# Attention inside a four-layer kernel: where the row of maxima stands in the DMA queue, and a ring without memsets

## The diff under test

The row of maxima goes from partitions 96 to 98 to partitions 72 to 74, right behind the 72 product rows, so the contraction has 75 rows. The memsets of the ring buffers go away; the rows of ones come by one DMA for each buffer from a small tile of ones. In the loop of SyncE the second half's maxima (`rows(i, 1)`) are issued ahead of the loads of the unit two ahead, `mirror(1)` goes out ahead of the loop, and in the latent attention the loads of unit 1 are issued ahead of the first row of maxima. The wait for the front's use of ring buffers 1 and 2 moves from GpSimd to SyncE.

```diff
-    MROW = 96
+    MROW = ROWS
...
+        ones = k.sb(f"{tag}_ones", [3, SEQ], BF16, ctx)
...
                     if i < RING and p == 0:
-                        sp.wait_ge(q_cleared[i], 1)
-                        sp.wait_ge(k_cleared[i], 2)
+                        front.before_ring(sp, i)
+                        sp.wait_ge(ones_set, 1)
+                        sp.dma_start(ka[i][MROW:KROWS, :, :], ones[:, :].unsqueeze(1).to_broadcast([3, nk, SEQ]))\
+                            .then_inc(ones_in[i], 16)
...
                 front.sync_first(sp, load_part)
                 mirror(0)
-                rows(0, 0)
                 if first_of[1 - units[0][1]] == 1:
+                    rows(0, 0)
                     front.sync_second(sp)
                     load(1)
+                    mirror(1)
                 else:
                     load(1)
+                    mirror(1)
+                    rows(0, 0)
                     front.sync_second(sp)
                 for i in range(UNITS):
-                    if i + 1 < UNITS:
+                    if 0 < i < UNITS - 1:
                         mirror(i + 1)
+                    rows(i, 1)
                     if i + 2 < UNITS:
                         load(i + 2)
-                    rows(i, 1)
                     if i + 1 < UNITS:
                         rows(i + 1, 0)
...
-                def clear(i):
-                    nc.gpsimd.memset(ka[i][64:MROW, :, :], 0.0).then_inc(k_cleared[i], 1)
-                    pool.wait_ge(k_cleared[i], 1)
-                    nc.gpsimd.memset(ka[i][MROW:KROWS, :, :], 1.0).then_inc(k_cleared[i], 1)
-                    pool.wait_ge(k_cleared[i], 2)
-                    nc.gpsimd.memset(qa[i][64:KROWS, :, :], 0.0).then_inc(q_cleared[i], 1)
-                    pool.wait_ge(q_cleared[i], 1)
-
-                clear(0)
+                nc.gpsimd.memset(ones[:, :], 1.0).then_inc(ones_set, 1)
+                pool.wait_ge(ones_set, 1)
                 front.gpsimd_first(pool)
...
-                front.before_ring(pool, 1)
-                clear(1)
                 front.gpsimd_second(pool)
-                front.before_ring(pool, 2)
-                clear(2)
...
                     if s == 0:
                         pe.wait_ge(mrow_sent[0], 48 * (i + 1))
+                        if i < RING:
+                            pe.wait_ge(ones_in[i], 16)
...
-    def before_ring(self, pool, slot):
-
-        for p in range(3):
-            pool.wait_ge(self.sent[2 - slot][p], 32)
+    def before_ring(self, sp, slot):
+
+        for p in range(3 if slot else 0):
+            sp.wait_ge(self.sent[2 - slot][p], 32)
```

More of the change, by code:

```diff
@@ L319, in attention @@
         loaded = [k.sem(f"{tag}_loaded{i}") for i in range(2)]
-        mirrored = k.sem(f"{tag}_mirrored")
+        mirrored = [k.sem(f"{tag}_mirrored{i}") for i in range(2)]
         const_ready = k.sem(f"{tag}_const")
-        q_cleared = [k.sem(f"{tag}_q_cleared{i}") for i in range(RING)]
-        k_cleared = [k.sem(f"{tag}_k_cleared{i}") for i in range(RING)]
+        ones_set = k.sem(f"{tag}_ones_set")
+        ones_in = [k.sem(f"{tag}_ones_in{i}") for i in range(RING)]
         max_scored = k.sem(f"{tag}_max_scored")
@@ L389, in mirror @@
                         sp.wait_ge(max_taken, NM * (i - 1))
-                    sp.dma_start(qu[i % 2][64:128, :, :], qa[i % RING][0:64, :, :]).then_inc(mirrored, 16)
-                    sp.dma_start(ku[i % 2][64:128, :, :], ka[i % RING][0:64, :, BLK:SEQ]).then_inc(mirrored, 16)
+                    sp.dma_start(qu[i % 2][64:128, :, :], qa[i % RING][0:64, :, :]).then_inc(mirrored[i % 2], 16)
+                    sp.dma_start(ku[i % 2][64:128, :, :], ka[i % RING][0:64, :, BLK:SEQ]).then_inc(mirrored[i % 2], 16)
                 front.sync_first(sp, load_part)
                 mirror(0)
-                rows(0, 0)
                 if first_of[1 - units[0][1]] == 1:
+                    rows(0, 0)
                     front.sync_second(sp)
                     load(1)
+                    mirror(1)
                 else:
                     load(1)
+                    mirror(1)
+                    rows(0, 0)
                     front.sync_second(sp)
                 for i in range(UNITS):
-                    if i + 1 < UNITS:
+                    if 0 < i < UNITS - 1:
                         mirror(i + 1)
+                    rows(i, 1)
                     if i + 2 < UNITS:
                         load(i + 2)
-                    rows(i, 1)
                     if i + 1 < UNITS:
@@ L446, in max_unit @@
                     if n == 0:
-                        pe.wait_ge(mirrored, 32 * (i + 1))
+                        pe.wait_ge(mirrored[i % 2], 32 * (i // 2 + 1))
                     pe.wait_ge(max_taken, NM * i + max(n - 1, 0))
```

## The computation

```python
# first attention: 2 batches, 1024 tokens, 16 heads of 8, 4 heads of keys and values, not causal
scores = jnp.einsum('bhqd,bhkd->bhqk', q, k) / jnp.sqrt(jnp.float32(hd))
attn = jax.nn.softmax(scores, axis=-1)
attn = jnp.einsum('bhqk,bhkd->bhqd', attn, v)
...
# latent attention: the same tokens, 16 heads of 8, causal, keys of 16 heads
attn = jnp.where(causal_mask[None, None], -jnp.inf, attn)
attn = jax.nn.softmax(attn, axis=-1)
```

## The kernel as it stood

| what | value |
|---|---|
| time, median of 3 runs | 2193.99 us |
| time of the profiled execution | 2187.75 us |
| span of its trace | 2186.0 us |
| PE busy | 1787.0 us, 82% |
| DVE busy | 1546.9 us, 71% |
| ACT busy | 1390.4 us, 64% |
| POOL busy | 724.1 us, 33% |
| L488 matmul (second pass), both attentions | 276.5 us, 896 matmuls |
| L508 matmul (products with v), both attentions | 275.3 us, 3584 matmuls |
| L651 reduction (maxima), both attentions | 501.4 us, 512 reductions |
| L603 exponential, both attentions | 446.1 us, 896 activations |

### One profiled run, no edit

The page is one execution under the profiler, slowest core; times in us unless marked ns, Lnnn a source line. Parts: engine busy times, 40 slices in busy tenths (PEclk is TensorE's granted clock), DMA queues, the critical chain, the costliest instruction groups (busy, mean ns, idle before and its releaser), DMA issues. The chain is left out here.

```text
span 2186.0 us, 31618 instructions
## 1 busy us (share of the span) xinstructions
PE 1787.0 (82%) x10317; PEld 731.9 (33%) x10320; DVE 1546.9 (71%) x1536; ACT 1390.4 (64%) x2915; POOL 724.1 (33%) x400
## 2 busy tenths in 40 slices
PE   6899999986876676666766599688999977999985
PEld 1233333333333333333333234234333434333331
DVE  5788888825999999999999644646555624564563
ACT  2377777767999999999999233244445544344432
POOL 2100000002999999899999601300000000000000
PEclk8699999998787887878788799779888986999996
DMA  4211111003655666565565202223222000000000
GB/s 153 57 26 26 26 26 37 2 1 118 208 205 204 205 202 199 188 202 201 201 201 173 78 0 65 66 46 51 37 38 45 10 17 0 0 0 0 0 7 13
DMA packets 57823, 182.30 MB, mean 83 GB/s; under 512 B 8469, under 2 KB 11824, under 8 KB 56176
## 3 DMA queue, kind: packets, MB, share of 16 engines
q1 hardware_dynamic: 57424, 180.37, 27.4%
q10 hardware_dynamic: 288, 0.45, 0.1%
HBM read 160.60 MB, written 7.21 MB: 77 GB/s over the span
## 5 line engine op out<-in xcount | busy, mean ns | idle before, releaser
L603 ACT ACTIVATE attn_probs<-banks 128x512 f32<-128x512 f32 (+3 forms) x896 | 446.1, 550 | 298.9 <-PE banks L488 185.9
L651 DVE TENSOR_REDUCE attn_mx<-banks 128x1 f32<-128x1024 f32 (+7 forms) x512 | 501.4, 989 | 187.5 <-PE banks L460 130.7
L1725 POOL TENSOR_TENSOR hc<-st,ct 128x1024 f32<-128x1024 f32 x256 | 598.3, 2363 | 46.8 <-DVE st L1683 46.8
L1683 DVE TENSOR_TENSOR_SCAN st<-da,banks 128x1024 f32<-128x1024 f32 x256 | 566.7, 2269 | 19.6 <-DVE banks L1675 13.4
L1648 ACT ACTIVATE ut<-b_turned,x_now 128x128 f32<-128x128 f32 x1280 | 389.6, 387 | 3.2 <-PE banks L1541 1.5
L488 PE MATMUL banks<-attn_qa,attn_ka 99*128 99x512 bf16 (+3 forms) x896 | 276.5, 378 | 22.5 <-DMA attn_qa<-attn_mrow 20.5
L1640 ACT ACTIVATE da<-dt,a_now 128x1024 f32<-128x1024 f32 x256 | 284.1, 1136 | 10.6 <-DVE st L1683 8.9
L1541 PE MATMUL banks<-mats,ut 128*128 128x128 f32 x1280 | 233.5, 327 | 60.0 <-DVE st L1683 40.5
L508 PE MATMUL banks<-attn_probs,attn_vst 128*32 128x256 f32 (+3 forms) x3584 | 275.3, 378 | 4.1 <-ACT attn_osb L594 3.8
L1564 PE MATMUL banks<-hc,onecol 128*32 128x512 f32 x1024 | 179.3, 780 | 100.0 <-POOL onecol L1716 91.5
L1541 PEld LDWEIGHTS banks<-mats,ut 128*128 128x128 f32 x1280 | 182.7, 163 | 173.3 <-ACT ut L1648 102.6
(11 more groups left out here) (417 smaller groups left out, 1827.8 us busy)
## 6 DMA issues: line engine op xcount, KB each, us to landing
dt<-dt_rows SPq DMA_DIRECT2D x256, 512.0 KB, 4.2
attn_qa<-q_lin SPq DMA_DIRECT2D x144, 64.0 KB
attn_qu<-attn_qa SPq DMA_DIRECT2D x16, 512.0 KB, 4.2
attn_ka<-k_lin SPq DMA_DIRECT2D x72, 64.0 KB
moe_w<-in_moe_w SPq DMA_DIRECT2D x2, 2048.0 KB, 10.4
mats<-in_mats SPq DMA_DIRECT2D x1, 2876.5 KB, 15.1
attn_ku<-attn_ka SPq DMA_DIRECT2D x8, 256.0 KB, 5.0
q_lin<-qparts SPq DMA_DIRECT2D x6, 256.0 KB
```

The source lines that it names most:

```text
L603: nc.scalar.activation(probs[s % 4][:, jj, c0:BLK], scores_exp[jj][:, c0:BLK], ACT.Exp, scale=scale).then_inc(probs_ready, 1)
L651: nc.vector.reduce_max(mx[:, qt, j:j + 1], scores_max[n % 2][:, 0:w], AX.X)\
L1683: nc.vector.tensor_tensor_scan(st[n % 4][:, :], da[n % 4][:, :], pair[:, :, :].rearrange("p h t -> p (h t)"), 0.0, ALU.mult, ALU.add).then ...
L1725: nc.gpsimd.tensor_tensor(hc[n % 8][:, :], st[n % 4][:, :], ct[:, b * SEQ:(b + 1) * SEQ], ALU.mult)\
```

## On the chip

Faster: a run takes 2.5% less time than it did.

| | before | after |
|---|---|---|
| time, median | 2196.19 us (4 runs, 2191.32 to 2202.33) | 2142.49 us (4 runs, 2139.24 to 2143.30) |
| profiled execution, its span | 2187.75 us, 2186.0 us | 2139.24 us, 2137.5 us |

The ratio is 0.9746, with a 95% interval of 0.9723 to 0.9770. In a second comparison, on another occasion, the changed kernel took 2137.81 us beside 2188.98 us of before, ratio 0.9767 (0.9737 to 0.9798). One of the ten runs in experiment 2, at 2201.50 us, was in a slower state of the chip and does not enter its ratio.

What follows compares the result with a forecast made beforehand. PE bounds an undisturbed unit of the latent attention's main loop; waits for the row of maxima and slow matmuls lengthen others. Units 2 to 5 give 32 us, unit 0 20: 52 off 2194, so 2142 us, range 2122 to 2166.

Steps and rivals of the forecast that it cites:

- The long units: Latent attention, units 2 to 5: wait for the row and slow matmuls go, 8 us a unit, 32 us.
- the next first-half row: Latent attention main loop: this row, now behind the loads, has half a unit of slack.
- The rival: Later loads delay first-half row and mirror, PE waits at unit starts: near 2206 us; slower by over 0.5%: 0.02.
- one wait of 1.9 us for a row, in the last unit: Latent attention, last unit: a wait of about 2 us stays, as no load stands ahead of the row.
- Unit 0: Latent attention's first unit: 16.8 us of waits and part of the slow clock go, 66 to about 46 us.
- The memset that held DVE: Unit 0: DVE's 16-column cast took 3.53 us while POOL cleared a ring buffer; PE waited 6.7 us for DVE.
- 75 rows for 99: Contraction of 75 rows in place of 99: streams as many columns and gives nothing.
- the first attention: Attention before the latent one: shows no such waits, so it should not move.
- the 52 us forecast: Whole kernel: 32 us from units 2 to 5 plus 20 us from unit 0, off 2194 us.

Runs made afterwards that it cites:

- experiment 2: Changed kernel with one edit undone, the second half's row of maxima again behind the loads of the unit two ahead: 2183.35 us, ratio to before 0.9940.

## Looking back

### Why the prediction was right, and where it was not

**The main cause.** The kernel is faster because the row of maxima for the second half of the queries (three DMAs, 12 KB) no longer lands behind the loads of the unit two ahead (18 DMAs of 64 KB). With this one move made alone in the kernel before it took 2147.22 us beside 2188.98 us: 41.8 us of the 51.2 us that the full change gained in the same session (2137.81 us). With only this move undone, the changed kernel took 2183.35 us beside 2193.84 us of before. Sent on ACT's queue instead, in the kernel before, the row landed behind the loads too: PE was released 2.6 to 3.4 us after its last issue where it waited with the loads in flight, against 1.2 us where none are ahead. The Trainium skill, "DMA: Bandwidth & Descriptors", section "Queues, rings and completion order", puts both issuing queues on the same 16 DMA engines, and these releases agree.

**The long units.** The prediction took units 2 to 5 of the latent attention to fall by 8 us each, 32 us in all, since each wait for the row was followed by slow matmuls. That held: they went from 49.0, 48.7, 49.0 and 47.9 us to 40.4 us each, 33.0 us together. The windows over the four units, before and after, hold the same 1505 matmuls:

```profile
1510.84:1705.37 194.53, 177.28 (x1505) 71.84 (x1506) 107.38 (x185) 92.00 (x213) 0.00 (x0) 0.86 0.26 42
1495.63:1657.21 161.58, 156.47 (x1505) 67.09 (x1506) 107.24 (x185) 91.61 (x213) 0.00 (x0) 1.00 0.31 51
```

PE was busy 20.8 us less with them, which is the clock (0.86 before, 1.00 after), and idle 12.1 us less, which is the waits for the row (12.4 us). A sum of the waits alone would have found little more than a third of the gain.

**The slack of what now stands behind the loads.** The prediction gave the next first-half row half a unit. It was issued at 1520.58 us in unit 2, and the matmuls that need it began at 1536.0 us. But it stands behind the loads, which moved until about 1528 us, so what was to spare was less than 8 us. The rival, in which PE waits at the start of each unit instead of its middle, was priced near 2206 us without a sum and did not come about: after the change PE has one wait of 1.9 us for a row, in the last unit, as forecast.

**Unit 0: the step that was mis-sized.** The prediction took off 20 us, to 46 us: 16.8 us of waits, and 3.2 us because a part of the slow clock would go with them. It fell from 65.6 to 51.7 us, 13.9 us. The windows over unit 0, before and after, again hold the same matmuls:

```profile
1404.85:1470.45 65.60, 48.67 (x353) 18.34 (x354) 37.06 (x46) 22.78 (x52) 10.52 (x3) 0.68 0.28 56
1403.56:1455.24 51.68, 51.08 (x353) 18.94 (x354) 27.39 (x46) 22.87 (x52) 0.00 (x0) 0.66 0.23 40
```

PE was idle 16.3 us less: all the waits went (0.7 us is left for maxima, none for row or mirror). But it was busy 2.4 us longer, not 3.2 us shorter: the clock did not come back. It was at 0.50 in the 3.5 us before the unit began and stayed there until 1435 us, with PE busy 30.9 of 31.5 us, the last 16 us of them without a gap; it is 1.00 only from 1443 us on. Windows of the kernel after show it:

```profile
1403.50:1411.00 7.50, 7.40 (x36) 2.46 (x34) 4.89 (x5) 3.67 (x8) 0.00 (x0) 0.50 0.00 0
1411.00:1419.00 8.00, 7.54 (x50) 3.15 (x50) 3.63 (x13) 2.61 (x8) 0.00 (x0) 0.50 0.01 2
1419.00:1427.00 8.00, 8.00 (x52) 2.85 (x49) 3.35 (x6) 1.98 (x6) 0.00 (x0) 0.50 0.31 52
1427.00:1435.00 8.00, 8.00 (x41) 2.30 (x42) 3.78 (x9) 3.73 (x7) 0.00 (x0) 0.50 0.54 80
1435.00:1443.00 8.00, 8.00 (x55) 3.29 (x54) 3.89 (x6) 3.70 (x7) 0.00 (x0) 0.77 0.23 41
1443.00:1451.00 8.00, 8.00 (x75) 3.03 (x75) 4.72 (x6) 5.00 (x10) 0.00 (x0) 1.00 0.40 81
```

**The memset that held DVE.** The prediction read the 3.53 us of a 16-column cast (1415.07 to 1418.60 us) as DVE held by POOL's memset. That is right. In unit 0 of the kernel before POOL and DVE did:

```profile
1411.50 3.50 POOL L414 MEMSET attn_ka<- 32x4096 bf16 x1 [10.60 <-DMA k_lin<-attn_ka]
1415.06 3.51 POOL L416 MEMSET attn_ka<- 3x4096 bf16 x1
1418.62 3.51 POOL L418 MEMSET attn_qa<- 35x4096 bf16 x1
```

```profile
1411.58 3.46 DVE L662 TENSOR_SCALAR attn_mneg<-attn_mx 128x16 f32<-128x16 f32 x1
...
1418.84 3.32 DVE L665 CAST attn_mparts<-attn_mres 128x16 bf16<-128x16 f32 x1
```

Three operations of DVE end 0.03 to 0.04 us after a memset does, while the subtraction between them takes 0.18 us beside the third memset. Put back into the changed kernel, with nobody waiting for them, the memsets held an operation of DVE for 1.87 us, until 0.03 us after the last one ended. Without them these operations take 0.17 to 0.18 us. How the 9.4 us that came on top of the order divide between the memsets gone and the loads and mirror of unit 1 sent early was not separated; the two hang together, since with the early loads the memsets end before most of DVE's short operations begin.

**75 rows for 99.** Nothing was expected, and nothing came: in the first attention the matmul of the second pass takes 389 ns on average after and 388 ns before. That attention is unchanged, as forecast.

```profile
L485 PE MATMUL banks<-attn_qa,attn_ka 75*128 75x512 bf16 x506 | 157.4, 389 | 0.7
```

**The sum.** By stages, from the two traces: units 2 to 5 give 33.0 us, unit 0 gives 13.9 us, the main loop begins 1.3 us earlier, unit 1 gives nothing, and what comes after unit 5 gives 0.3 us. Together 48.5 us, which is 2186.0 - 2137.5. Against the 52 us forecast, unit 0 is 6 us short, the long units are 1 us over, and 1.6 us came where the prediction counted nothing. The medians, 2196.19 and 2142.49 us, differ by 53.7 us, in the second comparison by 51.2 us. The runs of before spread over 11 us, so it is in part luck that the forecast of 2142 us lies within 1 us of the measured time.

### What to carry to other kernels

A few kilobytes that an engine waits for should be issued ahead of a megabyte that is needed a unit later, whenever both can be; moving the small transfer to another engine's queue did not do the same, and stopped that engine for 2.08 us while it issued. Price a wait of PE by comparing a unit that has it with one that has not, since the slow matmuls behind the wait can cost more than the wait. And where a stage begins at the lower clock level, as unit 0 here, don't count on the clock coming back when its waits go: here 16.3 us less of idle time were worth 13.9 us.

### What the hardware did that was not expected

- The time that PE stayed at the lower level while busy differs widely: 12 us after the 3.65 us wait in unit 2 of the kernel before, but over 31 us in unit 0 of the kernel after, with two waits of under 1 us in the first half of it. What sets this length was not tried.
- Short idle times too were followed by the lower clock. With the row issued by ACT, PE waited 0.47 us and then 1.31 us within unit 2, and the granted clock was 0.50 from 1552 us on, with PE at work again. In unit 3 of the kernel before, PE fell idle between 1575.0 and 1575.5 us in its wait for the row, and the clock was 0.50 from 1576.0 us on; in unit 2 it fell idle between 1526.0 and 1526.5 us, and the clock was 0.50 only from 1528.5 us on.

```profile
1550.00:1552.00 2.00, 2.00 (x14) 0.60 (x14) 1.15 (x2) 0.95 (x2) 0.00 (x0) 0.64 0.00 0
1552.00:1554.00 2.00, 2.00 (x13) 0.55 (x12) 0.71 (x2) 1.56 (x3) 0.00 (x0) 0.50 0.00 0
```

- Whether the 18 loads of a unit were still moving when the row was issued varied with no change of order: unit 1 of the kernel before had its row behind the same number of loads as unit 2, issued as long after them (6.4 us), and had no wait; the loads moved at 100 to 106 GB/s there between 1474 and 1482 us, and at 68 to 75 GB/s in unit 2. Why is open.
